# Graph layers on one core: the copy of x from SyncE, weights prepared a phase earlier, ranks loaded a group ahead

### Which function is being tuned?

```python
h = relu(layernorm(x))
x = x + segment_sum(edge_weight[:, None] * h[src_of_edge_as_column], rows, N)   # _L0: x1
h = relu(layernorm(x))
# _L1: two GATv2 layers, 4 heads x 128, then 1 head x 256
xl, xr = h @ Wl, h @ Wr
g = xl[src] + xr[dst]
e = einsum('ehc,hc->eh', leaky_relu(g, 0.2), att)
alpha = softmax of e over the edges that share dst
out = segment_sum(alpha[:, :, None] * xl[src], dst, N) + bias
x = x + gat2(relu(gat1(h)))
```

### What does the change do?

SyncE alone issues the copy: chunks 0 to 5 in the constants phase, 6 to 8 in the block behind it, 9 to 19 in the order check, 20 to 45 behind the loads of the edge columns, and the rest in the scatter phase. Before, ScalarE issued chunks 0 to 25, from the order check on. The weights of the first projection are loaded by ScalarE and split by VectorE at the start of the scatter phase, those of the second in the first join. In the edge phases four row numbers are loaded into registers at once, and the rank rows are loaded one group ahead.

```diff
 constants:
+        @block.sync
+        def _(sp):
+            copy_chunks(k, sp, 0, 6)
 block behind it:
+                    copy_chunks(k, sp, 6, 3)
 order_edges:
+                copy_chunks(k, sp, 9, 11)
                 sp.wait_ge(loaded, 16 * 8)
-            @block.scalar
-            def _(act):
-                copy_chunks(k, act, 0, 8)
 edge_columns:
                 sp.dma_start(to, frm, allow_slow_non_contiguous=True).then_inc(loaded, 16)
+            copy_chunks(k, sp, 20, 26)
-            copy_chunks(k, act, 8, 14)
             act.wait_ge(values_ready, 1)
...
-            copy_chunks(k, act, 22, 4)
 weighted_scatter:
-            copy_chunks(k, sp, 26, k["x1_copies"])
+            copy_chunks(k, sp, 46, k["x1_copies"])
         @block.scalar
         def _(act):
+            w.load(act)
...
+            act.wait_ge(w.loaded, w.loads)
         @block.vector
...
             nc.vector.memset(k["lastidx"][:], SKIP).then_inc(s["padded"], 1)
+            w.split(nc, dve)
 join_tiles (first join only):
+            if w:
+                w.load(sp)
+                sp.wait_ge(w.loaded, w.loads)
             sp.wait_ge(ends_in, 16 * NC)
...
             nc.vector.tensor_tensor(pd[:], pj[:], ends[:, :, F:F + H], ALU.mult).then_inc(s["pd_ready"], 1)
+            if w:
+                w.split(nc, dve)
 edge_softmax:
                 S = Group(t)
-                r = t.slot // G
-                wait_count(sp, s["same_ready"], S.start - 5 * G)
-                settle(sp, k["passed"]["sp"])
-                sp.dma_start(rows[r][:], ranks_d[bass.ds(S.start * P, G * P)].partition_broadcast(P)
-                             ).then_inc(rows_in[r], 16)
+                r = (t.slot // G + 1) % 6
+                if not (t.static and t.n + G >= T):
+                    wait_count(sp, s["same_ready"], S.start - 4 * G)
+                    settle(sp, k["passed"]["sp"])
+                    sp.dma_start(rows[r][:], ranks_d[bass.ds((S.start + G) * P, G * P)].partition_broadcast(P)
+                                 ).then_inc(rows_in[r], 16)
...
-                for j in range(4):
-                    first = sp.value_load(k["begin"][0:1, bass.ds(t.n + j, 1)], min_val=0, max_val=k["n"])
+                _, firsts = nc.values_load_multi_w_load_instructions(
+                    k["begin"][0:1, bass.ds(t.n, 4)], engines=[mybir.EngineType.SP], min_val=0, max_val=k["n"],
+                    skip_runtime_bounds_check_because="a rank is the number of nodes before a node, at most n")
+                for j, first in enumerate(firsts):
                     sp.dma_start(xe_rows[c % 3][:, j].rearrange("p b w -> p (b w)"),
                                  xe[bass.ds(first, P), :]).then_inc(xe_in[c % 3], 16)
+            sp.dma_start(rows[0][:], ranks_d[0:G * P].partition_broadcast(P)).then_inc(rows_in[0], 16)
```

More of the change, by code:

```diff
@@ L620, in _, with weighted_scatter @@
                     at_n += 1
-def weighted_scatter(nc, k, x, x1, firsts_d, lasts_d, lastv, rowv, pads):
+def weighted_scatter(nc, k, x, x1, firsts_d, lasts_d, lastv, rowv, pads, wl, wr, w_parts):
     T, U = k["t"], 4
@@ L674, in weighted_scatter @@
         gathered, added = ph.sems("gathered", U), ph.sem("added")
+        w = Weights(ph, wl, wr, w_parts, k["a1"], k["h1"])
         names = ("cols_ready", "gidx_ready", "row_ready", "same_ready", "way_ready", "off_ready", "sidx_ready",
@@ L958, in _ @@
             pool.wait_ge(at_first_in, 16 * NC)
[L961 to L992, removed]
@@ new lines, with __init__, load, split @@
+class Weights:
+    def __init__(self, ph, wl, wr, parts, att, H):
+        self.KC, self.F = wl.shape[0] // P, wl.shape[1]
+        self.pair, self.parts, self.att, self.H = (wl, wr), parts, att, H
+        self.w = ph.sb("weights", [P, self.KC, 2 * self.F])
+        self.fold, self.junk = ph.sb("fold", [P, self.KC, 2 * H]), ph.sb("junk", [P, 2 * self.F])
+        self.loaded, self.folded, self.rounded = ph.sem("w_loaded"), ph.sem("w_folded"), ph.sem("w_rounded")
+        self.rest = ph.sem("w_rest")
+        self.loads = 16 * 2 * self.KC
+    def load(self, eng):
+        for i, w in enumerate(self.pair):
+            for c in range(self.KC):
+                eng.dma_start(self.w[:, c, i * self.F:(i + 1) * self.F], w[c * P:(c + 1) * P, :]
+                              ).then_inc(self.loaded, 16)
+    def split(self, nc, dve):
+        F, H, C = self.F, self.H, self.F // self.H
+        hi, lo = self.parts
+        dve.wait_ge(self.loaded, self.loads)
+        for c in range(self.KC):
+            if c:
+                dve.wait_ge(self.folded, c)
+            for i in range(2):
+                for h in range(H):
+                    a = i * F + h * C
+                    ins = nc.vector.tensor_tensor_reduce(self.junk[:, a:a + C], self.w[:, c, a:a + C],
+                                                         self.att[:, h * C:(h + 1) * C], LINEAR, 0.0, ALU.mult,
+                                                         ALU.add, self.fold[:, c, i * H + h:i * H + h + 1])
+            ins.then_inc(self.folded, 1)
+        w = self.w[:].rearrange("p k (i f) -> p k i f", i=2)
+        nc.vector.tensor_copy(hi[:, :, :, 0:F], w)
+        dve.wait_ge(self.folded, self.KC)
+        fold = self.fold[:].rearrange("p k (i h) -> p k i h", i=2)
+        if H == 1:
+            fold = fold.to_broadcast([P, self.KC, 2, hi.shape[3] - F])
+        nc.vector.tensor_copy(hi[:, :, :, F:], fold).then_inc(self.rounded, 1)
+        dve.wait_ge(self.rounded, 1)
+        nc.vector.tensor_tensor(lo[:, :, :, 0:F], w, hi[:, :, :, 0:F].bitcast(F32), ALU.subtract)
+        nc.vector.tensor_tensor(lo[:, :, :, F:], fold, hi[:, :, :, F:].bitcast(F32), ALU.subtract
+                                ).then_inc(self.rest, 1)
+        dve.wait_ge(self.rest, 1)
@@ L1019, in tail_count, with node_projections @@
     return 16 * (J * full + (1 if R.supers % U == q else 0))
-def node_projections(nc, k, x1, wl, wr, xl, xe):
+def node_projections(nc, k, x1, w_parts, xl, xe):
     R = k["rows"]
     U = 3
-    D, F, H = x1.shape[1], wl.shape[1], k["h1"]
+    D, F, H = x1.shape[1], k["f1"], k["h1"]
     C = F // H
@@ L1035, in node_projections @@
         ph = Phase(nc, ctx, "np1")
-        w_sb = ph.sb("w", [P, KC, 2 * F])
-        w_parts = [ph.sb(f"w_part{i}", [P, KC, 2, F + H], F32R) for i in range(2)]
         B = 2 * (F + H) // 3
@@ L1041, in node_projections @@
         c1 = 2 * B - (F + H)
-        fold = ph.sb("fold", [P, KC, 2 * H])
         xs = [ph.sb(f"x{q}", [P, J, D]) for q in range(U)]
@@ L1054, in node_projections @@
         ab = [ph.sb(f"ab{q}", [P, F]) for q in range(2)]
-        junk = ph.sb("junk", [P, 2 * F])
         own = [ph.sb(f"own{q}", [P, J, H]) for q in range(U)]
@@ L1061, in node_projections @@
         loaded, stored, scattered = ph.sems("loaded", U), ph.sems("stored", U), ph.sems("scattered", U)
-        names = ("weights", "order", "split", "stats", "moments", "root", "inverse", "shift", "normed", "turned",
+        names = ("stats", "moments", "root", "inverse", "shift", "normed", "turned",
                  "hT1_ready", "hT2_ready", "lp_ready", "rp_ready", "l_ready", "r_ready", "g_ready", "ab_ready",
@@ L1069, in _ @@
         def _(sp):
-            for i, w in enumerate((wl, wr)):
-                for c in range(KC):
-                    sp.dma_start(w_sb[:, c, i * F:(i + 1) * F], w[c * P:(c + 1) * P, :]).then_inc(s["weights"], 16)
             def load(t):
@@ L1094, in _ @@
         def _(dve):
[L1095 to L1099, removed]
             def statistics(t):
@@ L1219, in _ @@
         def _(pe):
-            pe.wait_ge(s["split"], 1)
             def transposes(t):
@@ L1531, in _, with join_tiles @@
             pipeline(pe, T, UN, [(6, closing(scores)), (10, closing(turn_back)), (3, expand), (19, total)])
-def join_tiles(nc, k, name, oute, H):
+def join_tiles(nc, k, name, oute, H, weights=None):
     T = k["t"]
@@ L1563, in join_tiles @@
         s = {n: ph.sem(n) for n in names}
+        w = Weights(ph, *weights) if weights else None
         block = ctx.enter_context(nc.Block())
@@ L1763, in combined_buffers, with node_hidden @@
     return b
-def node_hidden(nc, k, xl, oute, w2l, w2r, xl2, xe2):
+def node_hidden(nc, k, xl, oute, w_parts, xl2, xe2):
     R = k["rows"]
     U = 3
-    H, G = k["h1"], w2l.shape[1]
-    F = w2l.shape[0]
+    H, G, F = k["h1"], k["f2"], k["f1"]
     C = F // H
@@ L1777, in node_hidden @@
         ph = Phase(nc, ctx, "np2")
-        w_sb = ph.sb("w", [P, KC, 2 * G])
-        w_parts = [ph.sb(f"w_part{i}", [P, KC, 2, G + 2], F32R) for i in range(2)]
-        fold = ph.sb("fold", [P, KC, 2])
         b = combined_buffers(ph, U, H, oute.shape[1])
@@ L1789, in node_hidden @@
         ab = [ph.sb(f"ab{q}", [P, G]) for q in range(2)]
-        junk = ph.sb("junk", [P, 2 * G])
         own = [ph.sb(f"own{q}", [P, J, 1]) for q in range(U)]
@@ L1795, in node_hidden @@
```

(23 more changed lines are left out.)

### What does the profiler show before the change?

One profiled execution on the slowest core, in us unless ns is written; L12 is line 12 of the kernel. 1 busy time (PEld: TensorE's weight loads), 2 busy tenths in 40 slices (PEclk: granted clock), 3 DMA queues, 4 the chain that ended last, 5 costly groups with the idle time before them and its releaser, 6 DMA issues. The chain is left out here.

```text
span 6517.6 us, 128522 instructions
## 1 busy us (share of the span) xinstructions
PE 4656.5 (71%) x25998; PEld 3897.6 (60%) x25998; DVE 5022.4 (77%) x20950; ACT 3850.8 (59%) x10322; POOL 3872.8 (59%) x3946
## 2 busy tenths in 40 slices
PE   2256565666999999888888869999999967772000
PEld 1144444446999999844444459999999944441000
DVE  4266666665888888799989868999899887885666
ACT  0022222224777777688989958888888834442333
POOL 1388888883333333344444358888888776665776
PEclk9577777778999999999999979999999988996555
DMA  6644444455666666599999855555555488887998
GB/s 210 184 81 81 80 82 80 81 81 139 213 215 216 218 217 217 208 330 332 332 323 342 305 176 200 199 192 180 187 182 175 149 251 249 250 261 242 327 316 277
DMA packets 689264, 1365.57 MB, mean 210 GB/s; under 512 B 104740, under 2 KB 315133, under 8 KB 688872
## 3 DMA queue, kind: packets, MB, share of 16 engines
q1 hardware_dynamic: 448536, 799.43, 37.4%
q0 software_dynamic: 226656, 500.50, 27.7%
q10 hardware_dynamic: 13744, 62.56, 2.6%
HBM read 862.14 MB, written 623.75 MB: 228 GB/s over the span
## 5 line engine op out<-in xcount | busy, mean ns | idle before, releaser
L1351 POOL DMA_INDIRECT ed_gl<-xl,ed_idx x784 | 824.8, 1052 | 756.0 <-ACT ed_v L1378 459.8
L1957 PE MATMUL np_op<-np_w_part,np_hTa 128*128 128x258 f32 x6256 | 1042.8, 289 | 49.9 <-DVE np_lr L1861 49.5
L1527 PE MATMUL ed_spread<-ed_xe,ed_pick 128*128 128x258 f32 x2352 | 752.2, 431 | 365.5 <-DVE ed_pick L1406 325.9
L1957 PEld LDWEIGHTS np_op<-np_w_part,np_hTa 128*128 128x128 f32 x6256 | 858.9, 190 | 76.4 <-issue 75.9
L1527 PEld LDWEIGHTS ed_spread<-ed_xe,ed_pick 128*128 128x128 f32 x2352 | 412.6, 200 | 770.9 <-DVE ed_pick L1406 559.4
L1010 POOL DMA_INDIRECT xr<-np_lr,np_at x391 | 383.6, 981 | 819.5 <-ACT np_lr L1199 788.5
L1238 PE MATMUL np_lp<-np_w_part,np_hTa 128*128 128x344 f32 x3128 | 777.9, 332 | 0.0
L947 POOL DMA_INDIRECT x<-l_sums,l_sidx x392 | 618.0, 1577 | 259.9 <-issue 229.1
L1362 ACT ACTIVATE ed_ab<-ed_g 128x512 f32<-128x512 f32 (+1 forms) x784 | 410.3, 523 | 492.6 <-DVE ed_g L1414 478.2
L716 ACT ACTIVATE l_sd<-l_mv,kept_eps 128x4 f32<-128x4 f32 x98 | 29.1, 297 | 1037.6 <-DVE l_mv L866 1037.6
L1424 DVE CUSTOM_DVE_ANT_0 ed_ab<-ed_ab,kept_a,ed_g 128x128 f32<-128x128 f32 (+1 forms) x1960 | 635.5, 363 | 0.0
(11 more groups left out here) (282 smaller groups left out, 12730.8 us busy)
## 6 DMA issues: line engine op xcount, KB each, us to landing
oute<-ed_out SPq DMA_DIRECT2D x49, 2080.0 KB
ed_xe<-xr SPq DMA_DIRECT2D x392, 258.0 KB
xl<-np_lr SPq DMA_DIRECT2D x65, 1548.0 KB
np_l<-xl SPq DMA_DIRECT2D x65, 1536.0 KB
ed_xe<-xr SPq DMA_DIRECT2D x392, 129.0 KB
oute<-ed_out SPq DMA_DIRECT2D x49, 1032.0 KB
xl<-np_lr SPq DMA_DIRECT2D x65, 774.0 KB
np_x<-x SPq DMA_DIRECT2D x65, 768.0 KB
```

The source lines that it names most:

```text
L1351: pool.indirect_dma_start(gl[t.slot % U][:].rearrange("p b w -> p (b w)"), None, xl, bass.IndirectOffsetOnAxis(idx[S.q][:, S.j:S.j + 1], 0 ...
L1527: ins = nc.tensor.matmul(spread[t.slot % 2][:, b, 0:WB], pick[t.slot % 3][:], xe_rows[c % 3][:, t.slot % 4, b, :], start=True, stop=True)
L1957: ins = nc.tensor.matmul(op[q][:, i, 0:G + 2], h[:, c * P:(c + 1) * P], w_parts[part][:, c, i, :], start=(n == 0), stop=(n == 3 * KC - 1))
```

### How fast was the old version?

| | |
|---|---|
| median of 3 runs | 6524.1 us (6513.02 to 6526.28) |
| profiled execution | 6519.34 us, span 6517.6 us |
| busy: DVE / PE / PE weight loads | 5022.4 / 4656.5 / 3897.6 us |
| busy: POOL / ACT | 3872.8 / 3850.8 us |
| DMA | 1365.57 MB, mean 210 GB/s |

### Did it help?

The edit saved 2.5% of the run time.

The changed kernel takes 6358.74 us (6352.52 to 6360.36) against 6522.73 us before: ratio 0.9749, 95% interval 0.9732 to 0.9766. The profiled execution has a span of 6358.3 us.

A forecast was written before the change was run, and what follows sets the result against it. The prediction took the kernel as a chain of phases and costed each edit in the phase it touches: 26 (copy) + 6 + 2 (weights) + 68 (edge phases) = 102 us off 6524, so 6422 us, range 6370 to 6480.

The forecast's parts named there:

- The edge phases: Both edge phases: ranks a group ahead remove VectorE's rank-row waits; 20 of 44 and 48 of 85 us, 68 in all.
- The copy: Copy of x gating the first scatter-add: 46 chunks out by about the same moment, about 30 us go, 26 kept.
- The weights: Folding and splitting before each projection's first row: about 6 us go in the first, about 2 in the second.
- The way to a slower kernel: DMA engines limit both edge phases, weight work lengthens scatter and join, early phases stretch 40 us: about 6540 us; slower 0.03.

### Why was the prediction wrong?

The direction was right; the time, 6358.7 us, lies below the range of 6370 to 6480 us, and the gain of 164 us was 1.6 times the 102 forecast. The main cause of the gain is the two edits of the edge phases: with both undone and everything else kept, the kernel took 6487.1 us, so they are worth 128 us of the 164. The step that failed is the size of this term: the prediction gave it 68 us, and gave SyncE's shorter turn of register loads no figure, which alone brought 59.2 us in the second edge phase.

- **The edge phases, 68 us forecast, 128 measured: the step that failed.** The prediction counted 20 of 44.2 and 48 of 85.0 us of VectorE's waits for rank rows as gain, for two reasons: the DMA engines were already busy 0.91 and 0.87 of the time, and VectorE would wait more often for the spread rows (the xr rows that TensorE spreads to the edges). The phases became 45.7 and 76.5 us shorter in the traces, nearly the whole waits, and the waits for spread rows did not grow in sum: 9.3 and 13.7 us before, 11.6 and 11.1 after. The DMA share named a bound, and it was not worked out: at 0.92 of 1010.1 us and 0.87 of 674.5 us between the barriers, the engines were busy some 929 and 587 us, which leaves 81 and 88 us of room, more than the wait in each phase. The bound is a rough one, for the same product is 916 and 574 us in the changed kernel. The phases took 964.4 and 598.0 us, still above either figure. That the DMA engines begin to hold the phases there fits a run, but is not shown: with half of the score work left out, VectorE was busy 99.9 and 45.4 us less and the phases were only 14.0 and 7.9 us shorter.
- **Which edit earns it: right in the first edge phase, wrong in the second.** The prediction gave the gain to the ranks loaded a group ahead and gave the shorter turn of SyncE no figure. Loaded ahead, but with one value load per row again, they brought the first phase 38.2 us and the second 3.3, which is within what this phase varies by. Four row numbers loaded at once, with the rank rows at their old place, brought 8.3 and 59.2. In the second phase the limit was SyncE itself: before, it waited 23.8 us of 674.5. With ranks ahead alone it still waited 22.5 us of 675.2, and the lateness only moved from the rank rows to the xr rows (TensorE then waited 56.3 us for them). VectorE's wait named the DMA that came last, not the queue's lack of time. Together the edits bring 80.5 us there, more than 59.2 + 3.3: once SyncE has time to spare, the place of the rank rows matters too, and the 33.3 us of waits for them that were left with four numbers at once alone go down to 1.8.
- **What the shorter turn consists of.** The instructions on the two lines of the register loads in the second edge phase, before and after (ns min/median/max):

```profile
L1329 SPq FUSED_REGOPS  x680: 43/152/164, 5225.1 to 5870.6; - x170
L1329 SPq TENSOR_LOAD <-kept_begin x392: 262/273/1247, 5224.6 to 5870.3; - x196
L1329 SPq SEQ_ASSERT  x392: 18/18/29, 5225.3 to 5870.8; - x196
```

```profile
L1330 SPq TENSOR_LOAD <-kept_begin x98: 300/465/924, 5142.5 to 5707.1; - x98
L1330 SPq FUSED_REGOPS  x72: 43/46/57, 5241.8 to 5662.7; - x72
```

  The medians hide two kinds of register instruction, of about 50 and 152 ns. Summed over these records in the two traces, the load lines took 240 us of SyncE's time before (158 of them in the loads, 75 in the register instructions, 7 in the asserts) and 46 us after. Part of that comes back: the 392 issues of the row loads themselves took 133 us before and 196 after. Where nothing held them, four row loads in a row took half the time, before and after:

```profile
5460.85 3.84 SPq L1330 DMA_DIRECT2D ed_xe<-xr  x4
```

```profile
5462.17 1.90 SPq L1334 DMA_DIRECT2D ed_xe<-xr  x4
```

  The bound checks went with the single loads, so the saving is not the batching alone; no run separated the two. The Trainium skill, page "Perfetto Trace Analysis", section "What 'DMA-bound' means", lists the issuing engine's sequencer beside the DMA engines as a thing that such a kernel can be bound on. The trace agrees for the second edge phase, but not on the sign that the Trainium skill names there, a track solid with DMA slices: of the 473 us of SyncE's instructions in that phase, 188 were DMA issues and 240 the lines of the register loads. Between the instructions lay 143 us in gaps of at most 0.15 us, and only 59 us in longer ones (172 us after). The Trainium skill, page "DMA: Bandwidth & Descriptors", section "Issuing engines are not separate DMA queues", calls the time to start a DMA usually small beside the DMA itself; here the turn around each start set the phase, as it became 59.2 us shorter with the same data and a shorter turn, and the measurement decides.
- **The copy, 26 us forecast, 11 measured: a mis-sized term.** The mechanism held: the first scatter-add starts right behind the last chunk, and moved from 250.2 to 238.0 us. The prediction had 46 chunks out by the time at which 26 were, and that part of it failed. They were out at about 106 us, and the phases that issue them ended with them: the barrier behind the edge columns fell at 106.6 instead of 91.0 us, 5.3 of these 15.6 us already behind the order check, where SyncE was still issuing. Half of the 20 x 1.52 = 30 us was paid back there. The other 80 chunks took 1.56 us each instead of 1.53, 3 us more. No run undid the copy alone; this is read from the two traces.
- **The weights, 8 us forecast, 26 less in the two projections: a term too small, and another missing.** Put back at the start of the projections, load and split cost the kernel 11.1 us (6369.8 against 6358.7 us, with intervals that overlap). By the phases it was 8.0 us in the first projection, where 6 were forecast, and 6 to 11 in the second, where 2 were forecast because gathers would fill the time. In the join the split takes 6.9 us where VectorE waited 15.7 us before, and the join is only 0.5 us longer. Another 7.7 us of the first projection stay away even with the weights put back: TensorE starts 0.5% more matmuls per 1,000 us, as many with the weights put back as without. Why is open.
- **The way to a slower kernel**, in which nothing comes back in the edge phases, the weight work lengthens scatter phase and join, and the early phases stretch by 40 us, did not happen: the scatter phase became 26.7 us shorter, the first join 0.5 us longer, and the early phases 15.6 us longer.

### What carries over to other kernels?

When a wait ends on a DMA, look at the issuing queue's own waits before moving that DMA ahead: the queue that waited 24 of 675 us here was the limit, and a transfer moved forward in it only made another one late. A DMA share becomes a rough bound when it is multiplied by the span of its phase: compare the room that is left with the wait that goes, instead of discounting the gain by feeling. Work moved into an earlier phase can hold that phase's barrier; count the phase's new end before counting what it takes off the next one.

### What was not expected of the hardware?

Reading one number into a register of SyncE took 0.61 us in the second edge phase before (240 us for 392 numbers: the load, with a median of 0.273 us, and the register instructions and check on its line), beside 0.34 us for the DMA issue that used it; four numbers in one load took 0.46 us (46 us for 98 loads). And a projection with TensorE busy for the whole of 1,000 us, at a granted clock of 1.00, ran 6545 matmuls in the kernel before and 6580 in the changed one on the same data; why is open.
